# Evenly placed maxima, and three of four chunks handed over in the last steps of attention, with a fourth score bank

**Profile.** One profiled execution on the slowest core, in us unless ns is written; L12 is line 12 of the kernel. 1 busy time (PEld: TensorE's weight loads), 2 busy tenths in 40 slices (PEclk: granted clock), 3 DMA queues, 4 the chain that ended last, 5 costly groups with the idle time before them and its releaser, 6 DMA issues. The chain is left out here.

```text
span 2390.9 us, 38093 instructions
## 1 busy us (share of the span) xinstructions
PE 2126.1 (89%) x14223; PEld 732.7 (31%) x14223; DVE 1817.0 (76%) x2237; ACT 1710.6 (72%) x3432; POOL 316.7 (13%) x571
## 2 busy tenths in 40 slices
PE   6888989978999999999976959699999999998687
PEld 3332222233222222222225845422222222222365
DVE  6567898717799999999905459588999999995333
ACT  4676868856788888888872523468888888888443
POOL 3211110114000000000004065220000000000122
PEclk9999999989999999999997879899999999999788
DMA  2000000000001000000001100000100000000111
GB/s 66 2 2 1 2 2 1 2 1 1 1 1 41 1 2 1 1 1 1 2 1 60 47 21 1 1 1 1 41 1 2 1 2 1 2 1 1 40 53 53
DMA packets 39203, 27.75 MB, mean 12 GB/s; under 512 B 5005, under 2 KB 35706, under 8 KB 39034
## 3 DMA queue, kind: packets, MB, share of 16 engines
q1 hardware_dynamic: 36986, 21.28, 3.1%
q0 software_dynamic: 2048, 4.20, 0.6%
HBM read 16.88 MB, written 7.86 MB: 10 GB/s over the span
## 5 line engine op out<-in xcount | busy, mean ns | idle before, releaser
L712 DVE TENSOR_REDUCE MX<-PS 128x2 f32<-128x1024 f32 (+2 forms) x1344 | 1525.1, 1181 | 163.8 <-PE PS L640 131.3
L767 ACT ACTIVATE AR<-PS 128x512 f32<-128x512 f32 (+2 forms) x2688 | 1349.0, 589 | 198.0 <-PE PS L660 197.6
L660 PE MATMUL PS<-QT,KT 64*128 64x512 bf16 (+2 forms) x2688 | 812.2, 375 | 79.3 <-ACT AR L767 35.3
L640 PE MATMUL PS<-KT,QT 64*128 64x512 bf16 (+3 forms) x2688 | 845.5, 378 | 31.2 <-DVE MX L712 26.6
L673 PE MATMUL PS<-AR,V 128*9 128x512 f32 (+3 forms) x5376 | 685.4, 582 | 0.8 <-POOL AR L743 0.6
L660 PEld LDWEIGHTS PS<-QT,KT 64*128 64x128 bf16 x2688 | 205.8, 94 | 854.2 <-ACT AR L767 689.7
L640 PEld LDWEIGHTS PS<-KT,QT 64*128 64x128 bf16 x2688 | 192.2, 93 | 247.5 <-DVE MX L712 224.6
L585 PE MATMUL PS<-AR,W2S 128*128 128x512 bf16 x576 | 140.9, 382 | 1.9 <-DVE AR L560 1.4
L673 PEld LDWEIGHTS PS<-AR,V 128*9 128x9 f32 x5376 | 79.8, 88 | 151.9 <-issue 133.0
L750 DVE RECIPROCAL RC<-AR 128x16 f32<-128x16 f32 x48 | 11.7, 244 | 150.5 <-ACT AR L780 150.5
L731 POOL CAST MP<-NM 128x16 bf16<-128x16 f32 x48 | 9.5, 198 | 824.0 <-DVE NM L719 824.0
(11 more groups left out here) (191 smaller groups left out, 1447.0 us busy)
## 6 DMA issues: line engine op xcount, KB each, us to landing
W2S<-in_L_ffn_W_dram SPq DMA_DIRECT2D x16, 256.0 KB, 4.6
QT<-in_L_ffn_W_dram SPq DMA_DIRECT2D x2, 2048.0 KB, 8.2
AR<-slot_in_dram SPq DMA_DIRECT2D x12, 256.0 KB, 4.8
slot_out_dram<-AR SPq DMA_DIRECT2D x48, 64.0 KB, 1.5
slot_in_dram<-QT SPq DMA_DIRECT2D x1, 1536.0 KB, 7.5
QT<-AR SPq DMA_DIRECT2D x96, 6.0 KB
X<-in_L_attn_a_x_dram SPq DMA_DIRECT2D x4, 256.0 KB, 3.9
out_dram<-X SPq DMA_DIRECT2D x1, 1024.0 KB, 5.1
```

The lines of the kernel that those rows point to most:

```text
L640: ins = pe.matmul(dst, q, k, start=True, stop=not diagonal)
L660: pe.matmul(dst[:, lo:CHUNK], k, q, start=True, stop=True).then_inc(s["filled"], 1)
L712: dve.tensor_reduce(mx_[:, i % 2, tt, 2 * pair:2 * pair + 2, part], src, AX.X, ALU.max).then_inc(s["max"], 1)
L767: act.activation(dst, SB[n % 3][:, lo:CHUNK], ACT.Exp, scale=SCALE).then_inc(s["drained"], 1)
```

**Timings so far.**

- median of 3 runs: 2393.4 us (2392.47 to 2395.67)
- the profiled execution's own time: 2392.61 us
- its span: 2390.9 us
- PE busy: 2126.1 us (89%)
- DVE busy: 1817.0 us (76%)
- ACT busy: 1710.6 us (72%)
- POOL busy: 316.7 us (13%)
- mean granted TensorE clock: 0.956

**Computes.**

```python
x = x + causal_attention(_layernorm(x))          # softmax((Q K^T) / sqrt(8)) V, then @ Wo.T
x = x + ffn_block(_layernorm(x))
x = x + linear_attention(_layernorm(x))
x = x + ffn_block(_layernorm(x))

def ffn_block(x, ...):
    xn = _ln(x, ln1_g, ln1_b)
    q, k, v = split(xn @ Wqkv + bqkv)             # full attention over the 2048 rows
    attn = softmax(q k^T / sqrt(8))
    x = x + (attn v) @ Wo + bo
    xt = _ln(x, ln2_g, ln2_b)
    probs = softmax(xt @ gate_w)                  # 8 experts, the best one is taken
    moe_out = expert_of_the_best(xt) * max(probs)
    rm = gelu(xt @ rW1 + rb1) @ rW2 + rb2
    coef = softmax(xt @ coef_w + coef_b)
    return x + moe_out * coef[:, 0:1] + rm * coef[:, 1:2]
```

**Change tried.** Units of the maxima get a weight by their width, and are placed at a constant weight per step up to the deadlines that ask for the highest rate. Where an attention ends, the last 20 steps have no units; in eleven of them the output projection, residual, layernorm and transpose of chunks 0 to 2 (of 512 rows) are issued, in the PSUM banks of the maxima, and bank 3 joins the ring of score banks. The next stage does this for the last chunk alone; `project_out` is called only after the linear attention. `norm_dve` and `norm_pool` are no longer called in `experts`, and the 2 MB load of W1 moves from its start to the last steps of the attention ahead of it. The attention behind the causal one (`ready`) leaves out its statistics, normalising and first transposes; that of the second ffn block keeps them.

```diff
-    units, at = [], []
+    units, made = [], [0.0]
     for i, (b, g) in enumerate(groups):
-        first = len(units)
         shapes = []
         for tt in range(CT):
             seen = (CT * b + tt + 1) * P if causal else T
@@ -65,11 +65,19 @@
                 for pair in range(2):
                     shapes.append((i, tt, pair, part, width, causal and UNIT * part + width == seen))
         units += sorted(shapes, key=lambda u: u[3]) if i == 0 else shapes
-        n = len(units) - first
-        at += [start[i] - keys[b] - GAP + k * keys[b] // n for k in range(n)]
-    for k in range(len(units) - 1, 0, -1):
-        at[k - 1] = min(at[k - 1], at[k])
-    begin = at[0]
+        made += [made[-1] + 0.115 + 2 * u[4] / 960 for u in shapes]
+
+    due = [(start[i] - GAP, made[max(k for k, u in enumerate(units) if u[0] == i) + 1]) for i in range(len(groups))]
+    begin = -keys[0] - GAP
+    at, corner = [], (begin, 0.0)
+    while len(at) < len(units):
+        rate, to = max(((w - corner[1]) / (t - corner[0]), (t, w)) for t, w in due if t > corner[0])
+        while len(at) < len(units) and made[len(at) + 1] <= to[1] + 1e-9:
+            at.append(min(to[0] - 1, math.floor(corner[0] + (made[len(at)] - corner[1]) / rate + 1e-6)))
+        corner = to
+    for k in range(len(units) - 1, -1, -1):
+        at[k] = min([at[k], start[units[k][0]] - GAP - 1] + at[k + 1:k + 2])
+    tail = at[-1] + 1
...
+    hand = {}
+    for k, op in enumerate((("keep", 0), ("out", 0), ("keep", 1), ("out", 1), ("turn", 0), ("keep", 2), ("out", 2), ("turn", 1), None, None,
+                            ("turn", 2))):
+        hand[tail + 1 + k] = op or ("", 0)
+    return keys, groups, start, steps, units, early, duos, sched, hand, tail
...
+    HAND = ("t", "te", "o", "oe", "st", "mv", "ve", "rstd", "xh", "tt", "xt")
+
+    class Handover:
+
+
+
+        def __init__(self, s, first, W, dst, twice, turned, scale, bias, banks, kept):
+            self.s = {n: s[f"{first}_{n}"] for n in HAND}
+            self.W, self.dst, self.twice, self.turned, self.scale, self.bias = W, dst, twice, turned, scale, bias
+            self.banks, self.kept = banks, kept
+
+        def pe_keep(self, pe, k, c):
+            if k:
+                pe.wait_ge(self.s["te"], k)
+            for i in range(CT):
+                ins = pe.transpose(bank(self.banks[0])[:, P * i:P * i + P], XH[:, (CT * c + i) * P:(CT * c + i + 1) * P], IDF[:, :])
+            ins.then_inc(self.s["t"], 1)
+
+        def act_keep(self, act, k):
+            act.wait_ge(self.s["t"], k + 1)
+            if k >= 2:
+                act.wait_ge(self.s["o"], k - 1)
+            act.copy(self.kept[k % 2], bank(self.banks[0])).then_inc(self.s["te"], 1)
+
+        def pe_out(self, pe, k):
+            pe.wait_ge(self.s["te"], k + 1)
+            if k:
+                pe.wait_ge(self.s["oe"], k)
+            for i in range(CT):
+                ins = pe.matmul(bank(self.banks[1])[:, P * i:P * i + P], self.kept[k % 2][:, P * i:P * i + P], self.W, start=True, stop=True)
+            ins.then_inc(self.s["o"], 1)
+
+        def dve_out(self, dve, k, c):
+            a = slice(CHUNK * c, CHUNK * c + CHUNK)
+            dve.wait_ge(self.s["o"], k + 1)
+            dve.tensor_tensor(self.dst[:, a], bank(self.banks[1]), self.dst[:, a], ALU.add).then_inc(self.s["oe"], 1)
+            dve.wait_ge(self.s["oe"], k + 1)
+            for i in range(CT * c, CT * c + CT):
+                dve.bn_stats(ST6[:, 6 * i:6 * i + 6], self.dst[:, i * P:(i + 1) * P]).then_inc(self.s["st"], 1)
+            dve.wait_ge(self.s["st"], CT * (k + 1))
+            for i in range(CT * c, CT * c + CT):
+                dve.bn_aggr(MV[:, 2 * i:2 * i + 2], ST6[:, 6 * i:6 * i + 6]).then_inc(self.s["mv"], 1)
+
+        def pool_rstd(self, pool, k, c):
+            v = slice(CT * c, CT * c + CT)
+            var = MV[:, :].rearrange("p (t two) -> p t two", two=2)[:, v, 1]
+            pool.wait_ge(self.s["mv"], CT * (k + 1))
+            if self.twice:
+                pool.tensor_scalar(VE[:, v], var, 1.0 + 1e-5, 1e-10, ALU.mult, ALU.add).then_inc(self.s["ve"], 1)
+            else:
+                pool.tensor_scalar(VE[:, v], var, 1e-5, None, ALU.add).then_inc(self.s["ve"], 1)
+            pool.wait_ge(self.s["ve"], k + 1)
+            pool.tensor_tensor(RSTD[:, v], VE[:, v], MHALF[:, v], ALU.pow).then_inc(self.s["rstd"], 1)
+
+        def dve_norm(self, dve, k, c):
+            dve.wait_ge(self.s["mv"], CT * (k + 1))
+            dve.wait_ge(self.s["rstd"], k + 1)
+            dve.wait_ge(self.s["te"], k + 1)
+            for i in range(CT * c, CT * c + CT):
+                dve.tensor_scalar(XH[:, i * P:(i + 1) * P], self.dst[:, i * P:(i + 1) * P], MV[:, 2 * i:2 * i + 1], RSTD[:, i:i + 1],
+                                  ALU.subtract, ALU.mult).then_inc(self.s["xh"], 1)
+
+        def pe_turn(self, pe, k, c):
+            pe.wait_ge(self.s["xh"], CT * (k + 1))
+            if k:
+                pe.wait_ge(self.s["xt"], k)
+            else:
+                pe.wait_ge(self.s["oe"], 1)
+            for i in range(CT):
+                ins = pe.transpose(bank(self.banks[2])[:, P * i:P * i + P], XH[:, (CT * c + i) * P:(CT * c + i + 1) * P], IDF[:, :])
+            ins.then_inc(self.s["tt"], 1)
+
+        def act_turn(self, act, k, c):
+            act.wait_ge(self.s["tt"], k + 1)
+            act.activation(self.turned(c), bank(self.banks[2]), ACT.Identity, bias=self.bias, scale=self.scale).then_inc(self.s["xt"], 1)
...
+    XT = [arena(14336 + 512 * c, 512) for c in range(CHUNKS)]
+    XTT = KT[:, :].bitcast(F32)[:, 0:T]
+
+    def into_attention(s, first, banks, kept):
+        return Handover(s, first, AW[:, 3 * D:4 * D], X, True, lambda c: XT[c], GB[:, 0:1], GB[:, 1:2], banks, kept)
+
+    def into_experts(s, first, banks, kept):
+        return Handover(s, first, FW[:, 3 * D:4 * D], U, False, lambda c: XTT[:, CHUNK * c:CHUNK * c + CHUNK], GB[:, 2:3], GB[:, 3:4], banks, kept)
...
+        ready = tag == "first"
+        last = into_attention(s, "g", (6, 6, 6), [arena(0, 512)])
+        after = (into_attention if causal else into_experts)(s, "h", (0, 1, 2), [arena(8192 + 512 * k, 512) for k in range(2)])
...
-        SB = [bank(4), bank(5), bank(7)]
+        SCORE_BANKS = [4, 5, 7]
...
+        place, bank_of, before = {}, [], []
+        last_in = {b: -1 for b in SCORE_BANKS}
+
+        def next_entry():
+            b = min(last_in, key=lambda b: last_in[b])
+            bank_of.append(b)
+            before.append(last_in[b])
+            last_in[b] = len(bank_of) - 1
+            return last_in[b]
+
         for c, jobs in enumerate(early):
             for j in jobs:
-                place[j] = entries
-                entries += 1
+                place[j] = next_entry()
         for st, e in sched:
+            if st == tail + 1:
+                last_in[3] = -1
             for kind, i in e["jobs"]:
                 for j in duos[i] if kind == "spread" else ((kind, i),):
-                    place[j] = entries
-                    entries += 1
+                    place[j] = next_entry()
             if 0 <= st < n_steps:
                 for h in range(QUAD):
-                    place["exp", st, h] = entries
-                    entries += 1
+                    place["exp", st, h] = next_entry()
...
         def bank_free(pe, n):
-            if n >= len(SB):
-                pe.wait_ge(s["drained"], n - len(SB) + 1)
+            if before[n] >= 0:
+                pe.wait_ge(s["drained"], before[n] + 1)
+            elif bank_of[n] == 3:
+                pe.wait_ge(s["max"], len(units))
...
+                if not causal:
+                    sp.wait_ge(s["pv"], start[n_groups - 2])
+                    sp.dma_start(W1S.rearrange("p (e f) -> p e f", f=FFN), w1.rearrange("e p f -> p e f")).then_inc(s_w1, 16)
...
+                if ready:
                     dve_value_bias(dve)
-                dve_normalise(dve, 0)
-                dve_stats(dve, 2)
-                dve_normalise(dve, 1)
-                dve_left(dve, 0, 0)
-                dve_left(dve, 0, 1)
-                dve_stats(dve, 3)
-                dve_normalise(dve, 2)
-                dve_third_part(dve, 0)
-                dve_left(dve, 1, 0)
-                dve_left(dve, 1, 1)
-                dve_normalise(dve, 3)
+                    dve_left(dve, 0, 0)
+                    dve_left(dve, 0, 1)
+                    last.dve_out(dve, 0, CHUNKS - 1)
+                    dve_third_part(dve, 0)
+                    dve_left(dve, 1, 0)
+                    dve_left(dve, 1, 1)
+                    last.dve_norm(dve, 0, CHUNKS - 1)
+                else:
+                    dve_stats(dve, 0)
...
+                    op = hand.get(st)
+                    if op and op[0] == "out":
+                        if not causal:
+                            dve.wait_ge(s["u"], TILES + 1)
+                        after.dve_out(dve, op[1], op[1])
```

(130 more changed lines are left out.)

35 lines of the change are left out of this document (21 added, 14 removed).

**Effect.** Change in run time: +50.7%.

The changed kernel takes 3609.04 us (median of 4 runs, 3599.73 to 3612.79) against 2394.53 us of the kernel before (4 runs, 2392.47 to 2396.34). The ratio is 1.5067, with a 95% interval of 1.5032 to 1.5101. The span of its profiled execution is 3610.3 us, and the mean granted clock is 0.791, where it was 0.956.

What follows compares the result with a forecast made beforehand. The causal stage was taken as bound by TensorE, VectorE close behind, and the tails as fullest on ScalarE. The sum -14 - 17 - 35 + 9.5 = -56.5 us gave 2337 us, with 2316 to 2355 for 8 in 10.

Steps and rivals of the forecast that it cites:

- placed evenly: Causal stage: maxima spread evenly remove a loss of 3 to 5 us at each of three borders; 14 us off about 435.
- The likely case of the prediction: Whole kernel: the terms sum to -56.5 us, so 2337 us.
- Bunches: Causal stage, old placement: last eight maxima of a row of groups in one step at three borders, 3 to 5 us each.
- The slower end that was named: Three tails: handed-over transposes and projections hold up scores in TensorE's queue, 198 us against 66 saved, about 2525 us; slower 0.03.
- Even placement in the causal stage: Causal stage: border loss goes and half-idle VectorE of early steps takes maxima from late ones; 14 us off.
- From the causal to the full attention: Last causal context write to next attention's first projection: 19.6 us falls to about 7, second projection pair stops waiting; 17 us off.
- Into the experts: Attention to the gate, two transitions: 31 us pass, of which about 13.5 stay; saves 17.5 us, twice.
- The chain of the last chunk: Before the experts: one chunk's serial work from transpose to logits of four tiles keeps about 13.5 of 31 us.
- Added work in the tails: Three tails: six extra copies of 0.6 to 0.8 us cost 4 us each; 7.5 us together with the bank's return.
- 1.5 back by the fourth bank: Three tails: the fourth score bank returns perhaps 1.5 us against the added copies.
- ScalarE for the bound of these steps: Three tails, without maxima: ScalarE is the fullest engine, 25.76 us of 30, and VectorE idle.
- Faster had 0.95: Whole kernel: chance of faster by over 0.2% 0.95, within 0.2% 0.02, slower 0.03.

**Why the prediction was wrong.**

The change was forecast to take 57 us off and came out 1215 us slower. The forecast rested on what the lines of the placement were meant to do, units at a constant weight per step, and not on what they compute.

**The step that failed: "placed evenly".** The forecast took it that the new placement spreads the units of the maxima (two matmuls of TensorE and a reduction on VectorE each) evenly over the steps, and entered it as a gain of 14 us. But the list of weights reads the sum's last entry while the list is being made, so the weights of a group are never summed. In the full attentions 31 of a group's 32 units stand in a single step. TensorE takes its queue in order and makes all of them ahead of the next scores, at VectorE's pace of 1.13 us each. There are 32 such drains; in 28 of them ScalarE stands idle for 32.2 us ahead of an exponential, in the other four ahead of other work. Its idle time ahead of the exponentials grew from 198.0 to 1262.9 us, by 468 in each full attention and by 129 in the causal stage. A group takes 74.5 us in the mean where it took 40.0. Of the 1219 us between the two traces, 1036 lie between the first and the last maxima of the two full attentions, and 169 ahead of the last maxima of the causal one. This is shown: the kernel before with the new placement alone took 3667.7 us (one run), and the changed kernel with its weights summed (and units held behind their operands) took 2336.7 us, against 2392.1 of the kernel before, measured beside them. The likely case of the prediction, 2337 us, is the time of a kernel that the diff did not contain.

**Bunches were priced at 3 to 5 us each, for the three steps with ten units that the kernel before has.** The mechanism was read rightly there (ScalarE at 15.91 us of 30 while VectorE drains), and it is what the new placement multiplies. In the trace of the changed kernel the causal stage, with bunches of 4 to 8, comes to its last maxima at 633.3 us; with the weights summed it does so at 454.1. There the clock has a part: between two bunches (512 to 520 us; the granted clock over 480 to 540 us is 0.61) steps take 3.66 us and ScalarE waits 1.59 us for scores in each, where 2.37 us is usual. How the loss of this stage divides between drains and clock was not tried.

**The slower end that was named had the right mechanism and the wrong work.** It was that transposes and projections in TensorE's in-order queue hold up every score behind them. The queue did hold up the scores, but behind the units of the maxima. The handover itself does not: with the old placement, handover and fourth bank took 2351.0 us against 2392.1. Without the fourth bank it lengthens the three tails (the last 20 steps of an attention, which have no units) by 25.5 us, where the forecast's slower end had 198 us for it.

**The terms of the sum**, judged by the kernel with its weights summed, whose span is 2330.9 us against 2390.9:

- Even placement in the causal stage, 14 us: the last maxima come 10.1 us earlier (454.1 against 464.1). In the medians, the even placement is worth 14.3 us beside the same kernel with the old placement; a part of that lies in other stages, where the granted clock differed between the two traces.
- From the causal to the full attention, 17 us: from the last context write (GpSimd's last instruction of an attention) to the first negated maxima of the next attention it is 68.0 us against 84.3, so 16.3.
- Into the experts, 17.5 us twice: from the last context write to the gate's input, 32.0 and 32.8 us became 17.7 and 20.8, so 14.3 and 12.0. The chain of the last chunk was put at 13.5 us. Its four normalising instructions take 5.29 us there and 1.11 in the tail. GpSimd's add over 128 x 2048 values, 4.6 us long, now starts 0.4 us after the first of them; the third takes 4.52 us and ends 0.1 us after the add. The kernel before showed the same pair, eight instructions in 2.14 us alone and in 6.42 beside the add, and it was not counted:

```profile
1265.36 2.14 DVE L285 TENSOR_SCALAR XH<-U,MV,RSTD 128x128 f32<-128x128 f32 x8
...
1267.66 6.42 DVE L285 TENSOR_SCALAR XH<-U,MV,RSTD 128x128 f32<-128x128 f32 x8 [0.16 <-POOL RSTD L299]
...
1267.97 4.50 POOL L1077 TENSOR_TENSOR X<-X,U 128x2048 f32<-128x2048 f32 x1
```

The Trainium skill ("SBUF — State Buffer", section "SBUF: two separate sides") says that VectorE and GpSimd share one pair of ports as an exclusive lock: where VectorE's operation is in a mode that uses two ports, or reads two operands from SBUF, whichever engine starts first has the pair for its whole instruction, and the other is blocked. The trace agrees: the third instruction starts 0.15 us after the add and is held to its end. Which mode it runs in, no run here shows. The second time, another 3 us go before the first transpose, where by the code the phase clears its semaphores.

- Added work in the tails, 4 us each, and 1.5 back by the fourth bank: both too small, and the 1.5 was read from no row. Without the bank the three tails take 25.5 us more than before (9.5, 8.0, 8.0); the bank gives 28.8 back in the traces, and 20.5 in the medians (2371.5 against 2351.0). With both, and the weights summed, the tails end 2.3 us shorter than before, where 7.5 more were forecast. The prediction took ScalarE for the bound of these steps because it was the fullest engine, 25.76 of 30 us. It was not full: in each step it waited some 0.3 us for scores, and the ring of three banks tied TensorE to it. So it stands in the kernel before, in the last steps of the first full attention:

```profile
1198.03 2.06 ACT L767 ACTIVATE AR<-PS 128x512 f32<-128x512 f32 x4 [0.31 <-PE PS L660]
...
1200.40 2.06 ACT L767 ACTIVATE AR<-PS 128x512 f32<-128x512 f32 x4 [0.31 <-PE PS L660]
```

With four banks a step takes 1.97 us instead of 2.37.

- The rest, 5 us, lies in other stretches, 3.4 of it between the first gate's input and the maxima of the second full attention (299.0 us against 302.4). What made it was not tried.

That 2336.7 us falls on the 2337 of the forecast is luck in part. The transitions gave 9.4 us less than forecast, the even placement 3.9 less in the traces, the tails 9.8 more, and 5 us came from elsewhere.

With the old placement, the handover without the bank gave 20.6 us (2371.5 against 2392.1): of the 42.6 us that the three transitions give back in the traces, the tails take 25.5.

**The chances.** Faster had 0.95 because nearly every term of the sum was read from rows of the kernel before. None of them says what a schedule does that is computed ahead of the run. Working the new placement out for two groups of a full attention, where it should have left two units per step as before, would have shown the 31.

**What to carry to other kernels.**

Where a change computes a schedule, evaluate it and count what falls into each step before any duration is added up; a list that refers to its own last entry while it is being made does not accumulate. In an in-order queue, work that another engine drains belongs between the work that feeds the others, in portions that their buffers can hide: two units per step cost at most some 0.1 us here (2.46 us a step in the full attention, against 2.37 without units), 31 in one cost ScalarE 32 us. And an engine that is the fullest at 86% and waits the same 0.3 us in every step need not be the bound: look at what ends that wait; here one more bank took it away.

**What the runs showed of the hardware.**

- The granted clock fell in drains in which TensorE had a pair of matmuls every 1.13 us: 0.58 over 35.2 us, with pairs of 0.61 us instead of 0.39. It cost nothing there, since VectorE set the pace, and something behind it: eight value matmuls took 1.90 us instead of 1.05. The Trainium skill ("TensorE: Matmul & The Clock Gate", section "What's actually happening") says that the array runs at 1.2 or 2.4 GHz by how busy it has been; the trace agrees: the granted clock was 0.50, the lower of these levels, from 985 to 1012 us, and 1.00 again from 1035 to 1056 us, in the steps behind the drain.
- Exponentials of 128 x 512 without a gap take 0.49 us each (32 in 15.76 us); four in a row behind a wait take 0.52 each (2.07 us).
- Behind the barrier between the causal stage and the next attention, the clock over 24 us was 0.65 in one kernel and 0.83 in another with the same work there. The way to the first maxima took 71.6 us in the one and 67.7 in the other; what decided the clock is open.
